# A different order for the opening of a fused layer norm, linear and gated feed-forward kernel

### Which function is being tuned?

```python
xn = layernorm(x)                       # x: 4 x 2048 x 4096, f32
attn = einsum('bsi,oi->bso', xn, W) + b # W: 4096 x 4096
gate = silu((xn @ gate_w.T) * gate_s)   # gate_w, up_w: 11008 x 4096, int32
up   = (xn @ up_w.T) * up_s
ffn  = ((gate * up) @ down_w.T) * down_s
out  = x + attn + ffn
```

### What was edited?

In the TensorE order, the product P2 of unit 1 moves from sixth to fourth place, ahead of P5 of unit 0. In the order of the weight loads, unit 1's upper right quarter moves from sixth to fourth, so that unit 0's two lower quarters come fifth and sixth in place of fourth and fifth. On VectorE the second half of form F5 comes ahead of the first sum in place of behind it.

```diff
-MM_FIRST = [(0, "P1"), (1, "P1"), (0, "P2"), (0, "P5"), (0, "P6"), (1, "P2"), (0, "P7"), (1, "P5"),
+MM_FIRST = [(0, "P1"), (1, "P1"), (0, "P2"), (1, "P2"), (0, "P5"), (0, "P6"), (0, "P7"), (1, "P5"),
             (1, "P6"), (0, "P3"), (0, "P4"), (1, "P7"), (1, "P3"), (1, "P4")]
...
-            for n, (u, t, h) in enumerate(((0, 0, 0), (1, 0, 0), (0, 0, 1), (0, 1, 0), (0, 1, 1),
-                                           (1, 0, 1), (1, 1, 0), (1, 1, 1))):
+            for n, (u, t, h) in enumerate(((0, 0, 0), (1, 0, 0), (0, 0, 1), (1, 0, 1), (0, 1, 0),
+                                           (0, 1, 1), (1, 1, 0), (1, 1, 1))):
                 if n < 6:
                     g.wait_ge(s_x[n + 10], 16)
                 q_load(u, t, h)
...
             normalize(3)
             v.wait_ge(s_r, 4)
+            form_x5(1)
             sum1(0)
-            form_x5(1)
             sum2(0)
             form_x6(1)
             sum3(0)
```

### What does the profiler show before the change?

One profiled execution on the slowest core, in us unless ns is written; L12 is line 12 of the kernel. 1 busy time (PEld: TensorE's weight loads), 2 busy tenths in 40 slices (PEclk: granted clock), 3 DMA queues, 4 the chain that ended last, 5 costly groups with the idle time before them and its releaser, 6 DMA issues.

```text
span 3466.1 us, 60595 instructions; the slowest of 8 cores (3455.9 to 3466.1 us)
## 1 busy us (share of the span) xinstructions
PE 3418.9 (99%) x20528; PEld 2005.2 (58%) x20528; DVE 2334.6 (67%) x3330; ACT 352.1 (10%) x628; POOL 277.2 (8%) x496
## 2 busy tenths in 40 slices
PE   6999999999999999999999999999999999999999
PEld 3566666666666666666666654444444444444444
DVE  7888888888888888888888864345444454455443
ACT  4111111111111111111111100000000000000000
POOL 1100000000000000000000000000000000000000
PEclk9999999999999999999999999999999999999999
DMA  9866776666777666766667789977998889887885
GB/s 169 147 127 126 129 133 126 127 127 127 133 130 129 126 125 129 133 126 128 126 127 133 130 174 194 202 174 172 201 206 182 177 177 211 199 183 163 187 190 139
DMA packets 190571, 532.45 MB, mean 154 GB/s; under 512 B 20032, under 2 KB 42048, under 8 KB 185152
## 3 DMA queue, kind: packets, MB, share of 16 engines
q0 software_dynamic: 83136, 312.51, 56.9%
q1 hardware_dynamic: 73728, 155.24, 14.2%
q10 hardware_dynamic: 33408, 60.83, 5.0%
HBM read 754.47 MB, written 86.51 MB: 243 GB/s over the span
## 4 chain that ended last, share of the span: by engine, by line
PE 96%; DMA 3%; issue 1%; DVE 1%; DVEq 0%; POOL 0%; ACT 0%; POOLq 0%; ACTq 0%
PE ps L616 37%; PE ps L622 30%; PE ps L611 29%; DMA mem<-xq 1%; DMA mem<-dw 1%; DMA mem<-gp 1%; DVE mem L1265 0%; DVE mem L1236 0%; DVE mem L851 0%; DVE mem L987 0%; DVE mem L1072 0%; POOL mem L500 0%; DVE mem L1332 0%; DVE mem L1301 0%; DVE mem L1276 0%
## 5 line engine op out<-in xcount | busy, mean ns | idle before, releaser
L616 PE MATMUL ps<-mem 128*128 128x512 f16 x6048 | 1349.5, 379 | 8.4 <-DVE mem L987 6.4
L622 PE MATMUL ps<-mem 128*128 128x256 f16 x9408 | 1075.1, 273 | 3.0 <-DVE mem L1072 0.4
L611 PE MATMUL ps<-mem 128*128 128x512 f16 x4816 | 1042.4, 379 | 7.4 <-DVE mem L1265 6.9
L622 PEld LDWEIGHTS ps<-mem 128*128 128x128 f16 x9408 | 917.5, 98 | 173.3 <-issue 13.6
L616 PEld LDWEIGHTS ps<-mem 128*128 128x128 f16 x6048 | 592.1, 98 | 670.4 <-issue 13.2
L611 PEld LDWEIGHTS ps<-mem 128*128 128x128 f16 x4816 | 471.1, 98 | 578.5 <-issue 13.0
L1072 DVE TENSOR_TENSOR mem<-ps,mem 128x256 f32<-128x256 f32 x1008 | 406.5, 420 | 268.4 <-PE ps L622 212.6
L1265 DVE SCALAR_TENSOR_TENSOR mem<-ps,scl_sb,mem 128x512 f32<-128x512 f32 x144 | 108.0, 750 | 167.3 <-PE ps L611 165.4
L1019 DVE TENSOR_TENSOR mem<-mem 128x2048 f16<-128x2048 f16 x168 | 204.2, 1216 | 0.0
L507 POOL DMA_DIRECT2D mem<-up x172 | 91.0, 529 | 1343.8 <-PE ps L622 1115.4
L851 DVE TENSOR_TENSOR mem<-mem 128x2048 f16<-128x2048 f16 (+2 forms) x150 | 177.4, 1182 | 25.5 <-DMA mem<-dw 11.7
(11 more groups left out here) (61 smaller groups left out, 951.6 us busy)
## 6 DMA issues: line engine op xcount, KB each, us to landing
mem<-gp POOLq DMA_DIRECT2D x172, 512.0 KB, 8.3
mem<-up POOLq DMA_DIRECT2D x172, 512.0 KB, 7.1
mem<-dw POOLq DMA_DIRECT2D x64, 896.0 KB, 10.7
mem<-xst SPq DMA_DIRECT2D x84, 512.0 KB, 5.7
yac<-mem ACTq DMA_DIRECT2D x168, 256.0 KB, 8.5
mem<-yac SPq DMA_DIRECT2D x168, 256.0 KB, 8.1
mem<-dw POOLq DMA_DIRECT2D x32, 960.0 KB, 12.0
mem<-wt POOLq DMA_DIRECT2D x28, 1024.0 KB, 12.0
```

Of the source, the lines that this page charges most:

```text
L611: i = t.matmul(out, lhs(k), hg(c, f, k, 1), start=(start and k == 0), stop=(k == n - 1), skip_group_check=True)
L616: i = t.matmul(out3, lhs(k), xk(f, k), start=(start and k == 0), stop=(k == n - 1), skip_group_check=True)
L622: i = t.matmul(out[:, 0:256], w[:, o + k * 128:o + (k + 1) * 128], x(k), start=(start and k == 0), stop=(k == 7), skip_group_check=True)
```

### What were the times without the change?

| | us |
|---|---|
| device time, median of 3 runs (3490.9 to 4092.0) | 3490.95 |
| span of the profiled execution, slowest core (core 3) | 3466.1 |
| spans of the 8 cores | 3455.9 to 3466.1 |
| TensorE busy (99% of the span) | 3418.9 |
| VectorE busy (67%) | 2334.6 |
| TensorE's longest wait, at about 70 us, for VectorE's L987 | 6.4 |

### What happened to the run time?

Change in run time: -0.47%.

| | before | changed |
|---|---|---|
| median, all runs of the comparison (12 each) | 3490.93 us | 3489.53 us |
| undisturbed runs near 3464 to 3469 us | 1 of 9 | 4 of 7 |
| undisturbed runs near 3487 to 3493 us | 8 of 9 | 3 of 7 |
| mean of the lower ones | 3463.8 us | 3465.0 us |
| mean of the upper ones | 3491.1 us | 3488.8 us |

The ratio of the undisturbed runs is 0.9953, with a 95% interval of 0.9931 to 0.9975. The other runs, 3 and 5, took 3645 us or more, in the changed kernel with a far lower clock on half of the chip, and are left out of it; the medians of all runs in the first line still contain them.

A forecast was written before the change was run, and what follows sets the result against it. TensorE, with products filling 99% of the span, was taken as the bound. In the opening, minus 3.5 us for the product plus 1.8 for P5's later start gave 1.7, then about 1.6 us gain: 3489.4 us, between 3486.5 and 3492.3.

The forecast's parts named there:

- The starting time: Whole kernel: the time of the kernel before, from which a gain of about 1.6 us was taken to predict 3489.4 us.
- The range: Whole kernel: 3486.5 to 3492.3 us around 3489.4 us, with a chance of 0.98 for within 2%.
- A fourth product (P2 of unit 1) fills TensorE's gap: Opening, TensorE's 6.42 us wait from 69.9 us: a product of about 3.5 us fits there, its weights landing at 69.4.
- The first sum of weights on VectorE now waits for the sixth load: Opening: the load lands at 76.8 us, the sum takes 1.2, P5 starts at about 78.1, not 76.3, costing 1.8 us.
- The rival, in which the load lands with the seventh at 80 us: Opening: sixth load lands late, P5 starts at 81.3 us, kernel loses 1.5 us and takes 3492.5; no separate chance given.
- P7 starts as soon as VectorE has form F7 and TensorE is there: Opening, behind P5: P7 can start at about 87.0 us and ends near 90.7, against 92.3 before.
- the clock matters little: Opening, before P7: TensorE gets there at 85.1 us, or 87.4 if its clock falls again; P7 ends near 90.7 either way.
- The two times that the prediction set against each other: Opening, before P7: VectorE's work through F7 allows about 87.0 us; TensorE gets there at 85.1, or 87.4 at a lower clock.
- Nothing later takes the gain back: Rest of the kernel: it only shifts, TensorE runs without a gap until 120.2 us, and the gain stays about 1.6 us.

### Why the prediction missed the measured ratio, and how far it held in the opening

**What the change is worth, and the cause of the measured 0.9953.** The change shortens the opening by 0.9 us of 3460 (61.7 to 60.8 us, two profiles of each kernel; the opening is the stretch from the first block product to the first product of the next pair of units), and on a chip where the clock of undisturbed runs was hardly ever lowered the cores' spans fall by 0.8 us, with an error of 0.4. The measured ratio of 0.9953 comes from something else: in that comparison 8 of 9 runs of the kernel before had a level near 3491 us and only 3 of 7 of the changed one, the rest lay near 3464. That mix explains 12.4 of the 12.9 us between the means. In the changed kernel, whose clocks are listed, the upper level goes with one pair of neighbouring cores at a granted clock of 0.991, which is worth 28 us; of the kernel before one run near that level has its clocks listed, 3491.9 us in the second comparison, and four of its cores are lowered (0.986 to 0.995). With the same changed kernel run again in a second comparison the ratio was 0.9995 (0.9984 to 1.0006), and the kernel before was at the upper level in 1 of 20 runs; in a third comparison, on another chip than the second, every undisturbed run of both kernels had lowered clocks, at 3472 to 3487 us.

**Does the change alter the mix?** Not shown, and not wholly excluded. If 11 of 16 runs fall to the upper level whatever the kernel, 8 or more of them go to the kernel before by chance in 8 cases of 100. The share of lowered runs for one and the same kernel before was 8 of 9, 1 of 20 and 11 of 11 in the three comparisons (in the last a band from 3473 us up, not a level). So the chip or the hour moves it more than the two kernels ever differed side by side. Where the dips could be profiled, in the third comparison, they lay mostly in the down projection at 2500 to 3200 us, with TensorE busy throughout and its instructions untouched by the change. What stays open is the ratio of 0.9985 (0.9972 to 0.9998) on the chip where all runs had lowered clocks: 5 us, where the opening gave 1.6 by one profile of each kernel and the means differ by 2 us.

**The starting time.** The prediction took 3490.95 us for the time of the kernel before and subtracted 1.6. This is the step that failed: 3490.95 is the upper of two levels, and the changed kernel was at the lower one, 3465.0 us in the mean, in 4 of 7 runs. The number 3489.4 is close to the median of all changed runs, 3489.53, by accident: none of the changed kernel's undisturbed runs is a 3491 us run made 1.6 us shorter; four lie near 3464 to 3469. The sign was on the page: the profiled span was 3466.1 us, 25 us below the time in the line above it, where in the changed kernel a run's time is 1.5 us above its slowest span. A gap of that size meant that the timed and the profiled executions were not at the same level.

**The range.** 3486.5 to 3492.3 us was built from the opening's uncertainty of a few microseconds. It left out the 27 us between levels that both kernels have.

**A fourth product (P2 of unit 1) fills TensorE's gap, and starts without a wait.** Right: the fourth product follows the third at once on 7 of 8 cores, and on one after 0.5 us. It takes 3.45 us out of the time after the wait.

**The first sum of weights on VectorE now waits for the sixth load, and P5, the product that needs it, starts 1.8 us later.** Right: the sum starts 3.6 us later than before (forecast 4.1), F5 is ready by then, and P5 starts 1.5 us later by two profiles of each kernel (17.1 to 18.6 us after the first product). The rival, in which the load lands with the seventh at 80 us, did not occur: on the slowest core it landed at 77.3.

**P7 starts as soon as VectorE has form F7 and TensorE is there, with no other gap, so the clock matters little.** Wrong, and this is the term that was missed: the copy. P6 of unit 0 and P7 of unit 0 write the same bank of PSUM, with a copy of the bank by ScalarE between them. Before, P2 of unit 1, which writes another bank, ran between the two and hid the copy. Now P7 follows P6 directly and TensorE stands for 0.93 us, on all cores of all three profiles of the changed kernel, and on the slowest core F7 was already made (87.7 us, against a start at 89.6). The Trainium skill, "Perfetto Trace Analysis", section Optimizing Tensor Performance, advises that independent matmul groups rotate through different PSUM banks so that the evacuation of one overlaps the next; the traces agree: 0.93 us where two products of one bank came one behind the other, and no wait where a product of another bank stood between.

The two times that the prediction set against each other did come out close: over 16 cores of two profiles, F7 was complete between 0.9 us before and 0.25 us after the end of P6. But the clock matters by the copy. It fell in the gap (0.50 in the 4.7 us behind it on the slowest core), P5 and P6 took 9.0 us in the mean and not 6.9, and so the copy ended after F7. At the full clock P6 and the copy would have been done before F7, and P7 could have started about 1 us sooner; that is an estimate from these durations, no run shows it.

The sum, then: 3.45 for the product, less 1.5 for the later start, less 0.93 for the copy, less 0.14 that remains (behind the wait the matmuls lost 2.4 us to the lower clock and not 2.3), is 0.9 us, where 1.6 was forecast.

**Which part of the change does it.** With form F5 made ahead of the sum and nothing else changed, the opening goes from 61.7 to 60.4 us (61.66 to 60.43), a gain of 1.2 us. With only the two orders changed (TensorE's and that of the loads) it is 62.9, a loss of 1.2. With F5 in its new place, adding the orders takes 0.4 us back: P5 starts 2.9 us later (15.7 to 18.6) and the copy costs 0.93, against 3.45 for the product. That 0.4 is as large as the difference between two profiles of one kernel, so it is safer to say that moving the product and its load brought nothing; the whole gain comes from making F5 while VectorE waited for the weights anyway. The profile before had the hint: VectorE idle for 1.76 us just ahead of the first sum, with F5 waiting behind it.

**Nothing later takes the gain back.** Right within the error: over cores at a clock of 0.998 or more, the spans were 3459.7 us in the changed kernel and 3460.5 before (errors 0.4 and 0.2), 3459.0 with only F5 moved and 3462.3 with only the orders changed, in line with the openings.

### What carries over to other kernels?

Before a saving of microseconds is subtracted from a time, compare the time with the slowest span of the profile: if they differ by more than the 1.5 to 1.6 us seen between the two here, the timed and the profiled runs are at different levels, and a comparison of few runs measures the mix of levels. To find such an effect, use the spans of cores at full clock, not the slowest core's time. When a product is moved forward to fill a wait, look at what stood behind it: here its weights pushed other loads back, and the product that it had kept apart from its neighbour in the same bank now waited for a copy. Work that an engine can do while it waits for a load is worth moving there first.

### What did the runs show of the hardware?

With no change of code, one kernel ran near 3491 us in 8 of 9 undisturbed runs, at 3463 to 3469 in 19 of 20 in a second comparison, and at 3473 to 3486 in 11 of 11 in a third, on another chip than the second. In the third, the clock of the slowest pair went between 1.00 and 0.81 within 5 to 10 us (2605 to 2625 us), and neighbours in a pair go together (0.89 for cores 2 and 3 in the stretch from 2600 to 2650 us, where core 0 had 0.97). The Trainium skill, "TensorE: Matmul & The Clock Gate", section Seeing it yourself, names a peak-current limiter that passes 13 of 16 clock pulses, 81.2%, on a whole die; the 0.81 agrees. But in most undisturbed runs of the first two comparisons whose clocks are listed all 8 cores were at 0.998 to 1.000, and in the stretch above cores 2 and 3 were slowed far more than core 0 of the same die, in dips of microseconds.

After the wait in the opening the matmuls ran near the lower of TensorE's two clock levels, 1.2 of 2.4 GHz (a granted clock of 0.53 from 76.5 to 81.2 us on the slowest core of the kernel before). A shorter wait cost as much: in the mean of the cores, the 192 matmuls behind it took 43.6 us behind 6.2 us of wait in the kernel before, and 43.9 behind 5.1 us with only F5 moved, where twelve products of 3.45 are 41.4. Shortening the wait by a microsecond gave back nothing of the clock.
